# A long-convolution and feed-forward layer on one core: low half before the product, transposes moved to the DMA queue, down product one block later

## What was changed

In the loop over k VectorE computes `low` before `multiply`. The feed-forward input is no longer transposed on TensorE: ScalarE and VectorE split the normalised rows into two fp16 halves in the layout in which they stand, for two blocks ahead, and the sync queue issues two transposing DMAs a block (`turn`), which write the halves turned into `xh` and `xl`. The down product of block k-1 moves from behind part m = 1 to behind part m = 2 of block k. The last tile's sum goes to a buffer of its own (`zl`, with its own slots for the statistics), so that it doesn't wait until the tile before it has been normalised. The identity matrix and its load are gone.

```diff
--- before.py
+++ after.py
@@ -93,14 +93,15 @@
         xt = sb("xt", [P, XTS, KT, NB, P])
 
         with ExitStack() as ffn:
-            ident = sb("ident", [P, P], F32, ffn)
             wi = sb("wi", [P, 4, HID], I32, ffn)
             xr = sb("xr", [P, 2, NB, D], F32, ffn)
             wq = sb("wq", [P, 3, 2 * HID], F16, ffn)
-            xh = sb("xh", [P, 2, KT, NTOK], F16, ffn)
-            xl = sb("xl", [P, 2, KT, NTOK], F16, ffn)
+            xh = sb("xh", [P, 2, NB, KT, P], F16, ffn)
+            xl = sb("xl", [P, 2, NB, KT, P], F16, ffn)
             x1 = sb("x1", [P, 2, NB, D], F32, ffn)
             x1n = sb("x1n", [P, 3, NB, D], F32, ffn)
+            xhn = sb("xhn", [P, 2, NB, D], F16, ffn)
+            xln = sb("xln", [P, 2, NB, D], F16, ffn)
         xs = sb("xs", [P, XSS, 2, KT, P], F32R)
         bp = sb("bp", [P, (NS + 1) * D])
         posr = sb("posr", [P, 2, 2, P])
...
@@ -121,6 +122,7 @@
 
         yh, yl = (yh0, yh1), (yl0, yl1)
         junk = yl1[:, 0:NA // NSEG]
+        zl = x1[:, 0]
         wg = wq[:, 0].rearrange("p (k h) -> p k h", k=KT)
         wu = wq[:, 1].rearrange("p (k h) -> p k h", k=KT)
         wd = wq[:, 2].rearrange("p (k h) -> p k h", k=HM)
...
@@ -131,7 +133,7 @@
 
         b_state, b_out, b_y, b_norm = bank[1], bank[4:6], bank[6], bank[7]
         b_proj = bank[2:6]
-        b_t, b_g, b_u, b_d = (bank[0], bank[6]), (bank[7], bank[2]), (bank[3], bank[1]), (bank[4], bank[5])
+        b_g, b_u, b_d = (bank[7], bank[2]), (bank[3], bank[1]), (bank[4], bank[5])
 
         s_wf = sem("s_wf")
         wp_in = [sem(f"wp_in{k}") for k in range(3)]
...
@@ -174,7 +176,6 @@
         r_done = sem("r_done")
         z_done = sem("z_done")
         gated = sem("gated")
-        id_in = sem("id_in")
         w_in = [sem(f"w_in{k}") for k in range(4)]
         w_cast = sem("w_cast")
         xr_in = [sem(f"xr_in{k}") for k in range(2)]
...
@@ -187,7 +188,8 @@
         rstd = sem("rstd")
         const_ready = sem("const_ready")
         x1n_ready = sem("x1n_ready")
-        tr_done = sem("tr_done")
+        xh_in = [sem(f"xh_in{k}") for k in range(2)]
+        xl_in = [sem(f"xl_in{k}") for k in range(2)]
         xh_ready = sem("xh_ready")
         xl_ready = sem("xl_ready")
         g_done = sem("g_done")
...
@@ -319,7 +321,6 @@
                         for e in range(4):
                             load_weights(e)
                         load_rows(1)
-                        sp.dma_start(ident[:], IDENT).then_inc(id_in, 16)
                     for j in range(4):
                         s = NSUB * (u + 1) + j
                         if s + TSLOT < NU * NSUB:
...
@@ -332,6 +333,12 @@
                                 sp.wait_ge(gated, u * NGATE + 2 * j + 3)
                             load_gate(u + 1, j)
 
+                def turn(k):
+                    for src, dst, ready, done in ((xhn, xh, xh_ready, xh_in), (xln, xl, xl_ready, xl_in)):
+                        sp.wait_ge(ready, k + 1)
+                        sp.dma_start_transpose(dst[:, k % 2].rearrange("p b t n -> p (b t) n"),
+                                               src[:, k % 2].rearrange("p b c -> p (b c)")).then_inc(done[k % 2], 16)
+
                 def store(k):
                     sp.wait_ge(oo_ready, k * NB + NB + 1)
                     sp.dma_start(oview[:, k], oo[:, k % 2]).then_inc(out_done[k % 2], 16)
...
@@ -346,12 +353,20 @@
                     sp.wait_ge(w_cast, e - 3)
                     load_weights(e)
                 for k in range(3):
-                    sp.wait_ge(x1_ready, k + 1)
-                    load_rows(k + 2)
+                    if k < 2:
+                        sp.wait_ge(x1_ready, k + 1)
+                        load_rows(k + 2)
+                        turn(k)
+                    else:
+                        sp.wait_ge(x1_ready, k + 1)
+                        load_rows(k + 2)
                 for k in range(NA):
                     if k + 5 < NA:
                         sp.wait_ge(x1_ready, k + 4)
                         load_rows(k + 5)
+                    if k + 2 < NA:
+                        sp.wait_ge(u_done, (k + 1) * HM)
+                        turn(k + 2)
                     if k < NA - 1:
                         store(k)
                 store_half(NA - 1, 0)
...
@@ -428,21 +443,12 @@
                                        prod[:, n % 3, h, :], start=(h == 0), stop=(h == 1))
                     mm.then_inc(r_done, 1)
 
-                def transposes(k):
-                    pe.wait_ge(x1n_ready, k * NB + NB)
-                    if k >= 1:
-                        pe.wait_ge(xl_ready, k * KT)
-                    for t in range(KT):
-                        for b in range(NB):
-                            mm = pe.transpose(b_t[t][:, b * P:(b + 1) * P], x1n[:, k % 3, b, t * P:(t + 1) * P], ident[:])
-                        mm.then_inc(tr_done, 1)
-
                 def ffn_up(k, m, wt, dst):
-                    pe.wait_ge(xh_ready, k * KT + KT)
-                    pe.wait_ge(xl_ready, k * KT + KT)
+                    pe.wait_ge(xh_in[k % 2], (k // 2 + 1) * 16)
+                    pe.wait_ge(xl_in[k % 2], (k // 2 + 1) * 16)
                     for t in range(KT):
                         for v in (xh, xl):
-                            mm = pe.matmul(dst[:, :], wt[:, t, m * P:(m + 1) * P], v[:, k % 2, t, :],
+                            mm = pe.matmul(dst[:, :], wt[:, t, m * P:(m + 1) * P], v[:, k % 2, :, t, :],
                                            start=(t == 0 and v is xh), stop=(t == KT - 1 and v is xl))
                     return mm
 
...
@@ -530,10 +536,6 @@
                         if k == 1 and u + 2 < NU:
                             pe.wait_ge(norm_sum, u + 2)
                             norm(u + 2)
-                        if k == 10 and u == NU - 1:
-                            pe.wait_ge(id_in, 16)
-                            pe.wait_ge(toep_out, NU * NQ)
-                            transposes(0)
                         if u < NU and k < NE:
                             state(u, k)
                         if k >= 2 and u < NU:
...
@@ -541,6 +543,7 @@
                         if k == 14 and u == NU - 1:
                             pe.wait_ge(w_cast, 6)
                             pe.wait_ge(norm_sum, NU)
+                            pe.wait_ge(toep_out, NU * NQ)
                             gate_part(0, 0)
                         if k == NA - 1 and u == NU - 1:
                             up_part(0, 0)
...
@@ -554,9 +557,7 @@
                         if m >= 2 or k >= 1:
                             gate_part(k, m)
                             up_part(k, m)
-                        if m == 1:
-                            if k + 1 < NA:
-                                transposes(k + 1)
+                        if m == 2:
                             if k >= 1:
                                 if k == 1:
                                     pe.wait_ge(z_done, NU * NPAIR)
...
@@ -619,9 +620,10 @@
                         w_cast, 1)
 
                 def split_x(k):
-                    act.wait_ge(tr_done, k * KT + KT)
-                    for t in range(KT):
-                        nc.scalar.activation(xh[:, k % 2, t, :], b_t[t][:, :], ACT.Copy, scale=XS).then_inc(xh_ready, 1)
+                    act.wait_ge(x1n_ready, k * NB + NB)
+                    if k >= 2:
+                        act.wait_ge(xh_in[k % 2], k // 2 * 16)
+                    nc.scalar.activation(xhn[:, k % 2], x1n[:, k % 3], ACT.Copy, scale=XS).then_inc(xh_ready, 1)
 
                 def silu(k, m):
                     act.wait_ge(g_done, k * HM + m + 1)
...
@@ -708,20 +710,20 @@
                         if k in (0, 2, 4, 6) and 0 <= u - 1 < NU - NG:
                             square(u - 1, 4 + k // 2)
                         if u == NU - 1:
-                            if 1 <= k <= 6:
+                            if 1 <= k <= 4:
                                 cast(k - 1)
-                            if k == 8:
+                            if k == 5:
                                 norm1(0, range(NB))
-                            if k == 10:
                                 split_x(0)
+                            if k in (6, 7):
+                                cast(k - 2)
                             if k == 13:
                                 norm1(1, range(NB))
+                                split_x(1)
                 for k in range(NA):
                     silu(k, 0)
                     silu(k, 1)
                     high_h(k, 0)
-                    if k + 1 < NA:
-                        split_x(k + 1)
                     high_h(k, 1)
                     silu(k, 2)
                     if k + 2 < NA and k >= 1:
...
@@ -732,14 +734,16 @@
                         if m < HM - 1 and k + 2 < NA:
                             norm1(k + 2, range(2 * m - 6, 2 * m - 4))
                     high_h(k, HM - 1)
+                    if k + 2 < NA:
```

(51 more changed lines are left out.)

## What the kernel has to compute

```python
# X: 4 x 2048 x 256, three stages of causal convolution along the sequence, each with a gate
xp = (X @ Wp + bp).reshape(B, T, 4, D)
f = (pos @ Wf + bf).reshape(T, 3, D)
y = xp[:, :, 0, :]
for i in range(3):
    conv = irfft(rfft(y, axis=1, zero-padded) * rfft(f[:, i], zero-padded))
    y = conv * xp[:, :, i + 1, :]
x = layernorm(X + y)
gate, up = x @ wg.T, x @ wu.T          # 256 -> 768, int weights / 127
x = layernorm(x + (silu(gate) * up) @ wd.T)
```

## Baseline

| | |
|---|---|
| median of 3 runs | 840.88 us (840.73 to 841.27) |
| profiled execution, its time | 839.26 us |
| profiled execution, its span | 837.5 us |
| TensorE busy, whole span | 756.7 us, 90% |
| VectorE, ScalarE, GpSimd busy | 549.3, 497.3, 419.1 us |
| 166 to 540 us (projection's end and the stages): TensorE busy | 319.49 of 374 us, DMA share 0.79 |
| 600 to 760 us (feed-forward): TensorE busy | 160.00 of 160 us, DMA share 0.19 |
| granted TensorE clock, mean | 0.995 |

### Its profile

One profiled execution on the slowest core, in us unless ns is written; L12 is line 12 of the kernel. 1 busy time (PEld: TensorE's weight loads), 2 busy tenths in 40 slices (PEclk: granted clock), 3 DMA queues, 4 the chain that ended last, 5 costly groups with the idle time before them and its releaser, 6 DMA issues.

```text
span 837.5 us, 16270 instructions
## 1 busy us (share of the span) xinstructions
PE 756.7 (90%) x6068; PEld 556.2 (66%) x6068; DVE 549.3 (66%) x1092; ACT 497.3 (59%) x976; POOL 419.1 (50%) x483
## 2 busy tenths in 40 slices
PE   6999989998888888888888888888999999999994
PEld 5888878886666666666666666664556656655663
DVE  5787767777666666766666666765656665666544
ACT  4355544443676666767766555435777577667743
POOL 3455535442333333333423333569787777787543
PEclk9999999999999999999999999999999999999997
DMA  8669759998877678777877979501113111310101
GB/s 292 207 202 311 241 202 303 317 322 300 241 217 212 182 221 228 200 200 206 226 211 203 276 205 292 165 27 51 51 51 96 57 51 54 98 51 26 51 28 50
DMA packets 161997, 144.97 MB, mean 173 GB/s; under 512 B 4096, under 2 KB 145408, under 8 KB 161664
## 3 DMA queue, kind: packets, MB, share of 16 engines
q1 hardware_dynamic: 160064, 138.50, 54.5%
q10 hardware_dynamic: 1856, 5.44, 2.0%
HBM read 109.58 MB, written 34.34 MB: 172 GB/s over the span
## 4 chain that ended last, share of the span: by engine, by line
PE 81%; issue 8%; DVE 7%; POOL 2%; ACT 1%; DMA 0%; POOLq 0%; DVEq 0%; ACTq 0%
PE bank L373 21%; PE bank L445 18%; PE bank L427 14%; PE bank L466 9%; PE bank L386 7%; PE bank L407 4%; DVE yl L823 4%; PE bank L409 3%; PE bank L408 3%; DVE prod L790 2%; PE bank L437 1%; POOL x L232 1%; PE bank L504 1%; DVE bst L829 0%; DMA xt<-in_XT 0%
## 5 line engine op out<-in xcount | busy, mean ns | idle before, releaser
L980 POOL TENSOR_TENSOR y<-y,gate 128x512 f32<-128x512 f32 (+1 forms) x108 | 124.1, 1154 | 232.9 <-DVE y L814 221.3
L373 PE MATMUL bank<-wps,xs 128*128 128x512 f32 x768 | 182.0, 396 | 9.0 <-DVE wps L748 6.8
L790 DVE TENSOR_TENSOR prod<-bank,wfx 128x512 f32<-128x512 f32 x180 | 124.4, 691 | 100.1 <-PE bank L386 99.2
L427 PE MATMUL bank<-prod,ei 128*128 128x256 f32 x720 | 186.1, 381 | 0.0
L373 PEld LDWEIGHTS bank<-wps,xs 128*128 128x128 f32 x768 | 144.1, 189 | 41.0 <-POOL xs L1007 10.3
L445 PE MATMUL bank<-xh,wq 128*128 128x512 f16 x384 | 145.6, 379 | 2.0 <-DVE hf L855 1.6
L445 PE MATMUL bank<-xl,wq 128*128 128x512 f16 x384 | 145.5, 379 | 0.0
L1007 POOL TENSOR_TENSOR xs<-xt,xs 128x256 fp32r<-128x256 f32 x128 | 92.8, 741 | 104.6 <-ACT xs L577 104.5
L999 POOL TENSOR_TENSOR hl<-hf,hh 128x512 f16<-128x512 f32 x95 | 109.2, 1158 | 54.1 <-ACT hh L634 53.9
L407 PE MATMUL bank<-yh,toep 128*128 128x64 f16 x768 | 88.3, 193 | 49.0 <-issue 26.7
L427 PEld LDWEIGHTS bank<-prod,ei 128*128 128x128 f32 x720 | 122.8, 190 | 11.5
(11 more groups left out here) (76 smaller groups left out, 1259.5 us busy)
## 6 DMA issues: line engine op xcount, KB each, us to landing
toep<-filter_rows SPq DMA_DIRECT2D x43, 1024.0 KB, 6.8
gate<-gates SPq DMA_DIRECT2D x48, 512.0 KB, 3.6
xt<-in_XT SPq DMA_DIRECT2D x31, 512.0 KB, 5.4
gates<-st SPq DMA_DIRECT2D x24, 512.0 KB, 4.1
gates<-toep SPq DMA_DIRECT2D x24, 512.0 KB, 4.2
xr<-in_X SPq DMA_DIRECT2D x16, 512.0 KB, 4.9
out_x<-oo SPq DMA_DIRECT2D x15, 512.0 KB, 3.2
toep<-filter_rows SPq DMA_DIRECT2D x10, 512.0 KB, 7.2
```

The costliest lines, as they stand in the source:

```text
L373: mm = pe.matmul(b_proj[n % PBK][:, :], xs[:, n % XSS, hx, k, :], wps[:, hw, k, p * 512:(p + 1) * 512], start=(k == 0 and q == 0), stop=(k ...
L427: mm = pe.matmul(b_out[m % 2][:, half * W:(half + 1) * W], ei[:, h, e0 * P:(e0 + 1) * P], prod[:, n % 3, h, :], start=(h == 0), stop=(h == 1))
L790: nc.vector.tensor_tensor(prod[:, n % 3].rearrange("p r (c b) -> p r c b", b=NB), b_state[:, 0:W].rearrange("p (c b) -> p c b", b=NB).unsq ...
L980: nc.gpsimd.tensor_tensor(y[:, u % NG, a:a + count, :], y[:, u % NG, a:a + count, :], gate[:, a:a + count, :], ALU.mult).then_inc(gated, 1)
```

## Timing with the edit

The edit saved 5.3% of the run time.

The kernel after takes 796.47 us (794.98 to 797.12) beside 841.08 us for the one before, measured together: a ratio of 0.9467, 95% interval 0.9451 to 0.9484. The profiled execution has a span of 795.3 us (837.5 before), TensorE busy 736.9 us, 93%.

A forecast was written before the change was run, and what follows sets the result against it. The prediction took TensorE to bound the feed-forward blocks and, in the convolution stages, to wait unsaturated for VectorE's low half. Its terms: 841 - 44 + 10 - 4 = 803 us, range 780 to 828.

The forecast's parts named there:

- the mechanism of the gain: Convolution stages: with the low half computed in VectorE's idle time before the product, the Toeplitz matmuls start without a wait.
- the mechanism of the loss: Feed-forward blocks: down product after the third gate-and-up block no longer covers ScalarE, so TensorE stalls 1.7 us in 13 blocks.
- The convolution term: Idle before the Toeplitz matmuls goes: 88 pairs x 0.52 us = 46 us off, counted as 44 because of DMA.
- The feed-forward term: 14 blocks: transposes leave TensorE, 12 us off; stalls before gate block 2 add 22 us; net 10 us worse.
- The tail's term: At the kernel's end the last tile no longer waits for buffers the normalisation holds: 4 us off.
- The strongest way to slower: Feed-forward blocks: transposing transfers take longer than roughly 9 us; at 15 us each, kernel about 960 us; slower's chance 0.12.

## Looking back

### Why the prediction was right in its sum, and where its terms were off

The forecast was 803 us, range 780 to 828; measured were 796.47 us. The direction, the mechanism of the gain and the mechanism of the loss held; the sizes of the terms did not all hold, and that the sum still came within 7 us of the measured time is luck: misses of 13 us one way and 9 us the other met in it.

**The main cause of the outcome is the order of two VectorE instructions.** In the convolution stages TensorE stood idle before each group of Toeplitz matmuls, since VectorE computed the low half of their input after the product, although it had waited idle for the product's own input. With only that order changed the kernel took 783.95 us beside 840.35, ratio 0.9325 (0.9311 to 0.9339). The rest of the change gives 12.5 us of that back, and what gives it back is the place of the down product: with that product put back behind part 1 of the block, and the whole rest of the change kept, the kernel took 781.17 us, 15.3 less than with the full change.

**The convolution term was too small.** The prediction took 88 pairs at 0.52 us, the idle time shown before one matmul, makes 46, and took off 2 for DMA. Measured were 56.7 us with the order alone (355.3 to 298.6 us of stages). A pair shrank from 3.78 to 3.10 us, 0.68 us, and in the middle of the loop a stage went from 30.2 to 24.8 us. The step that failed is reading the idle bracket as the length of the wait: the profile models the ends of the matmuls, so they overlap, and the last product-readout matmul is drawn as 0.38 us long where the next start behind it, with no wait, comes after 0.22. So the bracket understates the gap by about 0.16 us. The distance between starts of the same matmul in two pairs, beside the distance of an undisturbed half pair (310.27 to 311.82, 1.55 us, so 3.10 for two), gives the right size.

88 pairs at 0.68 us would be 60 us. The 3 us that are missing with the order alone lie in the first and the eleventh stage, which shrank by 3.9 us each and not by 5.4. In the eleventh DMA did give something back: a Toeplitz matmul waited 1.3 us for its filter rows, and 1.8 us in the kernel after, where the share of the DMA engines was 0.90 between 200 and 500 us (0.89 with the order alone). In the first stage the trace of the order alone has a granted clock of 0.5 (1.2 GHz) for 3.4 us, from 207.1 us on, which the kernel after does not have there; its first stage is 1.5 us shorter.

**The feed-forward term had the right mechanism and was 4 us short.** The prediction said that the transposes' 0.87 us leave, that the down product behind part 2 no longer covers ScalarE, and that this makes 1.7 us of stall in 13 blocks, net 10 us worse. The chain behind the down product was forecast to reach the next silu's end after 10.3 us; it was 10.35 (638.15 to 648.50), and the stall before part 2 was 1.74 us. (The silu from which that chain was counted, at 719.10 in the kernel before, is the second behind the down product there and not the third; it is the one of part 3, the first behind the down product in the kernel after, so the sum stands.) A block went from 16.47 to 17.54 us, and the 14 steps from down product to down product cost 14.2 us net. Of the 4 us that were missing, 2.2 are the 0.17 us within part 2, where the up half waits for the first product, in 13 blocks. The forecast also took the transposes off 14 blocks, where only 13 of these steps have them (0.9 us), and had nothing for the last step, which grew from 15.98 to 16.36 us (0.4). The rest is rounding of the stall. That ScalarE's chain is the cause was shown twice: with ScalarE's split cut from 1.04 us to 0.21 the block fell by the same 0.83 us, to 16.71, and with the down product back behind part 1 the wait for the silu went away, the block fell to 16.30 us and the kernel to 781.17 us. The moved down product alone, with the transposes left on TensorE, cost 0.20 us a block (842.47 us, ratio 1.0023). So neither part does it alone: the move uses up ScalarE's slack, and then the 0.87 us that TensorE no longer spends and the 1.04 us of the split on ScalarE's path appear as stall nearly in full. The split is not new work for ScalarE: in the kernel before it took 1.06 us, behind the first two silus of a block. The change puts it ahead of the second normalisation, and so ahead of the next block's first silu; no run put it elsewhere.

**The last stage was missed.** The prediction has no term for VectorE's part of the split, which stands in the last convolution stage for the first tile. From its first to its last state matmul that stage took 26.55 us after and 22.87 with the order alone, 3.7 more. All three kernels that split rows in the last stage have 26.1 to 26.7 us there, the three without 22.9. The timeline of the kernel after shows the place:

```profile
491.39 2.86 POOL L234 TENSOR_TENSOR x<-y,xr 128x1024 f32<-128x1024 f32 x1
...
492.21 3.12 DVE L851 SCALAR_TENSOR_TENSOR xln<-x1n,xhn 128x1024 f16<-128x1024 f32 x1 [1.76 <-ACT xhn L626]
...
496.65 0.40 PE L401 MATMUL bank<-yh,ef 128*128 128x256 f16 x1 [4.78 <-DVE prod L794]
```

VectorE waits 1.76 us for ScalarE, then is held for 3.12 us in an instruction that takes 1.22 in the feed-forward blocks, and the product that TensorE needs stands behind it. TensorE is idle for 4.78 us. The idle time ahead of the matmuls of this stage adds up to 6.5 us, and to 4.4 with the order alone, which makes 2.1 of the 3.7. The rest is the clock: from 495.2 to 502.0 us the granted clock is 0.5 (1.2 GHz), and the four matmuls of one readout take 1.92 us in that time and 1.03 behind it:

```profile
497.26 1.92 PE L442 MATMUL bank<-prod,ei 128*128 128x256 f32 x4
...
503.27 1.03 PE L442 MATMUL bank<-prod,ei 128*128 128x256 f32 x4
```

No run took VectorE's part of the split alone out of this stage, so its share of the 3.7 us is read from the traces.

**The tail's term held roughly.** The prediction gave 4 us for the last tile's own buffers. From the 15th down product to the end the time fell from 28.1 to 23.5 us, but 1.73 of that is gate and up part 2, which now stands ahead of that down product: 2.9 us are the tail's. With the down product behind part 1 again, where no work has moved, it is 28.1 to 25.2, 2.9 us. In the kernel before, the last tile's sum waited until 829.42 for the normalisation of the tile before it; now it starts right behind the last down product:

```profile
782.44 4.82 PE bank L488 x44
787.25 0.02 issue
787.28 0.70 DVE x L864
```

This was read from the two traces; no run undid it alone.

**The transposing DMAs did not set the pace.** The strongest way to slower that the prediction named was that these transfers set the pace; they would have had to land later than the roughly 9 us they have. Their median from issue to landing was 5.6 and 4.6 us, the longest 7.6, and TensorE never waited for one. With them in place and the down product behind part 1, a block took 16.30 us, less than before:

```profile
xh<-xhn SPq DMA_TRANSPOSE x16, 5.6
xl<-xln SPq DMA_TRANSPOSE x16, 4.6
```

The terms as measured in the spans: stages -53.7 (with the last stage's 3.7 in it), blocks +14.2, the way to the first down product +1.1 and the end -4.6 (the 1.73 us of part 2 moved from the second to the first of these two), the start +0.9, which nothing here explains: -42.1, the difference between 837.5 and 795.3 but for rounding. The forecast was -44 + 10 - 4 = -38. The gain in the stages was 13 us larger than forecast (57.4 against 44, the last stage apart). Against it stood 3.7 us of loss in the last stage that were not seen, 4 us in the blocks and 1 us in the tail.

### What to carry to other kernels

When an engine idles ahead of one instruction and computes what another engine waits for behind it, swap the two: two lines here were worth 56 us of 840, and the rest of the change together cost 12.5. Before moving work so that it no longer covers another engine's chain, add up that chain to where the next wait ends; a move that is free alone (0.2 us a block) can make all of a later saving vanish (0.87 us of TensorE's work a block, here). Size a wait by the distance between starts of the same instruction in two rounds, not by the idle time that is drawn before it.

### What the runs showed of the hardware

**VectorE and GpSimd hold each other up, for nearly the whole instruction.** The low half of the feed-forward input was computed before from PSUM and SBUF (0.69 us for each half) and is now computed from two SBUF inputs (1.22 us where it ran freely). Started at 492.21 while GpSimd added (until 494.25), it ended at 495.33, 1.08 us after GpSimd's end: it did almost no work beside it. GpSimd's addition took 2.86 us, as long as elsewhere (2.86 to 2.91). The other way round, GpSimd's subtraction of 1.16 us took 2.00 to 2.24 us where it fell on that VectorE instruction, once in each of 14 blocks; over all 95 its mean rose from 1158 to 1285 ns, and in the kernel before none took over 1.18 us:

```profile
614.71 1.22 DVE L851 SCALAR_TENSOR_TENSOR xln<-x1n,xhn 128x1024 f16<-128x1024 f32 x1
...
614.93 3.12 POOL L1002 TENSOR_TENSOR hl<-hf,hh 128x512 f16<-128x512 f32 x2 [2.81 <-ACT hh L636]
```

Two such subtractions take 3.12 us here and 2.27 when undisturbed. The Trainium skill, page "SBUF — State Buffer", section "SBUF: two separate sides", says that VectorE and GpSimd share a pair of SBUF ports which one instruction holds to its end, and that a VectorE operation with two SBUF inputs takes part in this against a GpSimd operation that reads SBUF. The trace agrees in both directions: VectorE's 1.22 us became 3.12, and GpSimd's 1.16 us became 2.00 or more. It was not tested by a run that changes only the operands' place.

**A transposed byte keeps the DMA engines busy longer than a plain one.** The same stretch of feed-forward blocks, 560 to 740 us, in the kernel with the order alone and then in the kernel after (busy us of PE, weight load, DVE, ACT, POOL; then granted clock, DMA share and GB/s):

```profile
560.00:740.00 180.00, 180.00 (x1135) 112.21 (x1134) 106.23 (x307) 124.82 (x241) 135.34 (x164) 1.00 0.18 58
```

```profile
560.00:740.00 180.00, 161.52 (x987) 95.62 (x988) 101.21 (x277) 115.92 (x216) 136.74 (x152) 1.00 0.42 90
```

58 GB/s of plain transfers take a share of 0.18, which is 322 GB/s at a full share; the 32 GB/s that came with the transposes take 0.24 more, 133 GB/s at a full share, a factor of 2.4. That charges the transposes with all of the increase. The packets in the same two stretches, taken by themselves, give less: in the kernel after, the transposed packets (256 B, 27.8 ns on average) come to 147 GB/s and the plain ones (1 KB, 56.4 ns) to 290, a factor of 2.0; in the other kernel the plain ones come to 319 GB/s, a factor of 2.2. The Trainium skill, page "Advanced Engine Details and Errata", section "X-Bar Transpose (TRN2)", states that transposing DMAs are as fast as regular ones. The busy shares here say otherwise, by a factor of 2.0 to 2.4, for SBUF to SBUF transfers of 256 KB. Whether the turning or the smaller packets make it is not separated by any run. They were never the limit in this kernel, and their rate at saturation was not measured.

**TensorE's clock fell in a long idle time, and stayed low for different times.** Within the 4.78 us of idle time in the last stage the granted clock fell to 0.5 at 495.2 us, in the kernel after, and stayed there for 6.8 us. With the down product behind part 1 again it fell in the same 4.78 us of idle time, but stayed at 0.5 for 3.4 us, and that stage took 26.11 us instead of 26.55.
